# Routed-expert stage of a transformer block: one buffer and loops replaced by rings and straight-line tiles

## What was changed

The routed rows go into a ring of eight buffers, loaded six tiles ahead, with one semaphore for each buffer. The tile's three extra columns are read where they were loaded, so the copies into `tail` are gone. gb is gathered two tiles ahead into four buffers; y has six buffers; both rings lie in `xs`, so VectorE's first tile waits for the store of `xs`. The null rows are written by eight plain transfers of SyncE from a register address. The first table has 12 tiles instead of 16, the last 13 instead of 9, so 26 tiles add to `sum_dram` and 13 to `out`. The second table is filled after all scatters. All loops over tiles are written out.

```diff
-FIRST = 16
-LAST = 9
+FIRST, LAST = 12, 13
 MIDDLE = TILES - FIRST - LAST
 DIRECT = FIRST + MIDDLE
-SLOTS_Y = 4
-SPARE = 5
-PEELED = 6
+XG_RING, Y_RING, GB_RING = 8, 6, 4
+AHEAD = 6
...
-            scatters(b)[:TT] + [("table", 1), ("tile", 4)] + scatters(b)[TT:] + [("tile", 5), ("table", 2)] +
-            [("fill", e) for e in range(E)])
+            scatters(b)[:TT] + [("tile", 4)] + scatters(b)[TT:] + [("table", 1), ("fill",), ("tile", 5), ("table", 2)] +
+            [("tile", k) for k in range(6, TILES)])
...
+def loads_to(k):
+    return k // XG_RING + 1
...
-        xg = scratch(ROW)
+        xg = [scratch(ROW) for _ in range(XG_RING)]
...
-        y_rows = [sb(f"y_rows{i}", [P, D]) for i in range(SLOTS_Y)]
-        gb_rows = [sb(f"gb_rows{i}", [P, D]) for i in range(2)]
+        y_rows = [xs[:, i, :] for i in range(Y_RING)]
+        gb_rows = [xs[:, Y_RING + i, :] for i in range(GB_RING)]
...
+            def load_rows(k):
+                if k == FIRST:
+                    sp.wait_ge(table_ready, 2)
+                    for i in range(TT):
+                        sp.wait_ge(scattered[i], 16 * 2 * B)
+                    sp.wait_ge(filled, 16 * E)
+                    sp.wait_ge(null_stored, 16)
+                if k == DIRECT:
+                    sp.wait_ge(table_ready, 3)
+                if k >= XG_RING:
+                    sp.wait_ge(y_stored, 16 * (k - XG_RING + 1))
+                if k == DIRECT - 1 + XG_RING:
+                    sp.dma_start(out.rearrange("b t d -> (b t) d"), sum_dram[0:N, :]).then_inc(out_copied, 16)
+                slot = k % XG_RING
+                row = sp.value_load(table[0:1, 1, k:k + 1], min_val=0, max_val=NULL_ROW)
+                sp.dma_start(xg[slot], routed_dram[bass.ds(row, P), :]).then_inc(xg_loaded[slot], 16)
...
+                if key[0] == "fill":
+                    sp.wait_ge(fill_ready, 1)
+                    for e in range(E):
+                        row = sp.value_load(fill_i[0:1, e:e + 1], min_val=0, max_val=NULL_ROW)
+                        sp.dma_start(routed_dram[bass.ds(row, P), :], null_rows[:, :]).then_inc(filled, 16)
+                if key[0] == "tile":
+                    if key[1] == 0:
+                        sp.wait_ge(table_ready, 1)
+                        for i in range(TT):
+                            sp.wait_ge(scattered[i], 16 * 2 * (B - 1))
+                        sp.wait_ge(pv_done, 4 * GROUPS)
+                        for k in range(AHEAD):
+                            load_rows(k)
+                    if key[1] + AHEAD < TILES:
+                        load_rows(key[1] + AHEAD)
...
-            def load_rows(k, first=False):
-                row = sp.value_load(table[0:1, 1, bass.ds(k, 1)], min_val=0, max_val=NULL_ROW)
-                if not first:
-                    sp.wait_ge(tail_copied, k)
-                sp.dma_start(xg, routed_dram[bass.ds(row, P), :]).then_inc(xg_loaded, 16)
...
+            def gather_gb(k):
+                pool.wait_ge(xg_loaded[k % XG_RING], 16 * loads_to(k))
+                if k >= GB_RING:
+                    pool.wait_ge(y_copied, k - GB_RING + 1)
...
+            def store_rows(k):
                 pool.wait_ge(y_copied, k + 1)
+                if k >= 1:
                     pool.wait_ge(y_stored, 16 * k)
+                if k == DIRECT:
+                    pool.wait_ge(out_copied, 16)
...
-                    gather_gb(k, slot_of(k), k % 2)
+                        gather_gb(0)
+                        gather_gb(1)
+                    if k + 2 < TILES:
+                        gather_gb(k + 2)
                     if k >= 1:
-                        store_rows(k - 1, slot_of(k - 1), (k - 1) % SLOTS_Y, summed, first=(k == 1))
-                elif kind == "fill":
-                    e = key[1]
-                    pool.wait_ge(fill_ready, 1)
-                    pool.indirect_dma_start(
-                        out=routed_dram[:, :], out_offset=bass.IndirectOffsetOnAxis(ap=fill_i[:, e:e + 1], axis=0),
-                        in_=null_rows[:, :], in_offset=None).then_inc(filled, 16)
+                        store_rows(k - 1)
...
-            with pe.Fori(PEELED, TILES - 1, 2) as k:
-                for n in range(2):
-                    middle(k + n, (PEELED + n) % 2)
...
             def tile(k):
-                gated(k, k % 2)
+                gated(k)
                 if k + 1 < TILES:
-                    rows_out(k + 1, slot_of(k + 1), freed_by(k + 1))
+                    rows_out(k + 1)
                 if k + 2 < TILES:
-                    take_weights(k + 2, k % 2)
+                    take_weights(k + 2)
                 if k >= 1:
-                    y_out_of(k - 1)
+                    y_out(k - 1)
...
                         dve.wait_ge(table_ready, 1)
+                        dve.wait_ge(x1_stored, 16 * (B + 1))
```

More of the change, by code:

```diff
@@ L264, in build @@
         up_w = [scratch(W2).rearrange("p (c j f) -> p c j f", c=2, j=DK) for _ in range(2)]
-        tail = [scratch(3) for _ in range(SLOTS_Y + SPARE)]
         xs = sb("xs", [P, NT, D])
@@ L313, in build @@
         base_e = sb("base_e", [P, E])
-        part_base = sb("part_base", [P, E])
         tags = sb("tags", [P, NT, TAGS], I32)
-        y_rows = [sb(f"y_rows{i}", [P, D]) for i in range(SLOTS_Y)]
-        gb_rows = [sb(f"gb_rows{i}", [P, D]) for i in range(2)]
+        y_rows = [xs[:, i, :] for i in range(Y_RING)]
+        gb_rows = [xs[:, Y_RING + i, :] for i in range(GB_RING)]
         null_rows = sb("null_rows", [P, ROW])
-        fill_f = sb("fill_f", [P, E])
-        fill_i = sb("fill_i", [P, E], I32)
+        fill_f = sb("fill_f", [1, E])
+        fill_i = sb("fill_i", [1, E], I32)
         count_f = sb("count_f", [1, E])
@@ L328, in build @@
         skipped = sb("skipped", [1, E])
[L329 to L332, removed]
+        tile_no = sb("tile_no", [1, MIDDLE])
+        tab_a = sb("tab_a", [1, MIDDLE, E])
+        tab_b = sb("tab_b", [1, MIDDLE, E])
+        tab_v = sb("tab_v", [1, 4, MIDDLE])
         table = sb("table", [1, 2, TILES], I32)
@@ L395, in build @@
         pool_step = sem("pool_step")
-        xg_loaded = sem("xg_loaded")
+        xg_loaded = [sem(f"xg_loaded{i}") for i in range(XG_RING)]
         xg_turned = sem("xg_turned")
@@ L400, in build @@
         up_w_ready = sem("up_w_ready")
-        tail_copied = sem("tail_copied")
         gate_mm = sem("gate_mm")
@@ L408, in build @@
         y_stored = sem("y_stored")
-        store_turn = sem("store_turn")
-        gather_turn = sem("gather_turn")
         gb_stored = sem("gb_stored")
-        gb_loaded = [sem(f"gb_loaded{i}") for i in range(2)]
+        gb_loaded = [sem(f"gb_loaded{i}") for i in range(GB_RING)]
         x1_stored = sem("x1_stored")
@@ L416, in build @@
         STEPS = attention_steps()
-        IDENT_MADE, CAUSAL_MADE, V0_MADE, NULL_MADE, V1_MADE, CONSTS = 2, 4, 5, 6, 7, 16
+        IDENT_MADE, CAUSAL_MADE, V0_MADE, NULL_MADE, V1_MADE, CONSTS = 2, 4, 5, 6, 7, 15
         ON_ACT = ("h_cols", "values", "z_cols", "h2_cols", "router")
@@ L440, in wait_evacuated @@
             eng.wait_ge(act_evac if who == "act" else dve_evac, count)
[L442 to L450, removed]
         def stack_turn(u):
@@ L632, in late_constants @@
                                 allow_small_or_imprecise_dtypes=True))
-                const(pool.iota(part_base[:, :], pattern=[[REGION, E]], base=0, channel_multiplier=1,
-                                allow_small_or_imprecise_dtypes=True))
                 const(pool.iota(tags[:, :, 0], pattern=[[P, NT]], base=0, channel_multiplier=1))
                 const(pool.iota(tags[:, :, 1], pattern=[[1, B], [0, TT]], base=0, channel_multiplier=0))
-                const(pool.iota(tile_no[:, :], pattern=[[1, FIRST]], base=0, channel_multiplier=0,
+                const(pool.iota(tile_no[:, :], pattern=[[1, MIDDLE]], base=0, channel_multiplier=0,
                                 allow_small_or_imprecise_dtypes=True))
@@ L640, in late_constants @@
                 made(CONSTS)
-            def gather_gb(k, slot, half):
-                pool.wait_ge(tail_copied, k + 1)
-                pool.sem_inc(gather_turn, 1)
+            def gather_gb(k):
+                pool.wait_ge(xg_loaded[k % XG_RING], 16 * loads_to(k))
+                if k >= GB_RING:
+                    pool.wait_ge(y_copied, k - GB_RING + 1)
                 pool.indirect_dma_start(
-                    out=gb_rows[half][:, :], out_offset=None, in_=gb_dram[:, :],
-                    in_offset=bass.IndirectOffsetOnAxis(ap=tail[slot][:, 1:2].bitcast(I32), axis=0)).then_inc(gb_loaded[half], 16)
-            def store_rows(k, slot, turn, target, first=False):
+                    out=gb_rows[k % GB_RING], out_offset=None, in_=gb_dram[:, :],
+                    in_offset=bass.IndirectOffsetOnAxis(ap=xg[k % XG_RING][:, BATCH:BATCH + 1].bitcast(I32), axis=0)
+                ).then_inc(gb_loaded[k % GB_RING], 16)
+            def store_rows(k):
```

(125 more changed lines are left out.)

1 line of the change is left out of this document (removed).

## The program it belongs to

```python
mod = (_silu(c) @ wmod).reshape(4, 6, 1, -1)
sa, ca, ga, sb, cb, gb = ...                 # ga, gb are kept at least 0.25 in size
h = _layernorm(x) * (1 + ca) + sa
x = x + ga * attention(h)
h = _layernorm(x) * (1 + cb) + sb
probs = softmax(h @ gate_w);  topk_vals, topk_idx = top_k(probs, 2)
gate = silu(einsum('td,edf->etf', h, w1));  up = einsum('td,edf->etf', h, w3)
expert_out = einsum('etf,efd->etd', gate * up, w2)
x = x + gb * einsum('te,etd->td', combine, expert_out)   # combine: top-2 weights
```

## Baseline

| stretch, us | PE busy | granted PE clock | DVE busy | POOL busy | DMA share |
|---|---|---|---|---|---|
| 340 to 370 | 25.85 of 30 | 0.89 | 21.47 | 18.33 | 0.37 |
| 370 to 400 | 24.76 of 30 | 0.94 | 14.44 | 21.34 | 0.43 |
| 400 to 430 | 27.60 of 30 | 1.00 | 12.48 | 12.95 | 0.40 |
| 430 to 460 | 28.92 of 30 | 1.00 | 13.64 | 12.95 | 0.38 |
| 460 to 508 | 46.18 of 48 | 1.00 | 21.71 | 20.71 | 0.37 |
| 508 to 545 | 28.54 of 37 | 0.91 | 11.56 | 12.95 | 0.46 |
| 545 to 596 | 37.42 of 51 | 0.93 | 16.16 | 18.71 | 0.31 |

### One profiled run, no edit

How to read it: one execution, slowest core, us unless ns; L and a number is a source line. 1 busy time by engine, 2 the same in 40 slices (tenths; PEclk the granted TensorE clock), 3 DMA queues, 4 the chain that set the end, 5 groups by cost and what they waited for, 6 DMA issues and landing times.

```text
span 596.1 us, 10612 instructions
## 1 busy us (share of the span) xinstructions
PE 504.8 (85%) x3514; PEld 361.0 (61%) x3515; DVE 332.2 (56%) x778; ACT 179.5 (30%) x374; POOL 224.7 (38%) x244
## 2 busy tenths in 40 slices
PE   4958796999898989999865897879999999976991
PEld 1421353456554645455344887868888889876890
DVE  4458663766789668893473585443535353532430
ACT  1320253665665546657712100000010101010100
POOL 3420011112422454156083147754343535333342
PEclk9985697999999999999975997989999999997997
DMA  8399472807382465583771143443434333453331
GB/s 289 100 145 213 123 132 52 138 6 133 58 127 46 113 119 114 89 280 113 262 268 54 38 72 98 108 79 61 72 55 77 60 72 56 76 147 83 72 55 25
DMA packets 47394, 63.78 MB, mean 107 GB/s; under 512 B 5364, under 2 KB 37308, under 8 KB 47328
## 3 DMA queue, kind: packets, MB, share of 16 engines
q1 hardware_dynamic: 37952, 47.82, 34.6%
q0 software_dynamic: 9408, 15.54, 14.4%
HBM read 44.05 MB, written 21.39 MB: 110 GB/s over the span
## 4 chain that ended last, share of the span: by engine, by line
PE 41%; DMA 21%; issue 12%; DVE 10%; POOL 8%; SPq 3%; ACT 1%; DVEq 1%; POOLq 0%; ACTq 0%
PE mx L882 13%; DMA arena<-routed_dram 7%; DMA arena<-split_dram 6%; PE pv L1007 4%; PE st L892 4%; PE mx L963 4%; PE st L990 3%; SPq L522 3%; DMA split_dram<-arena 3%; DMA sum_dram<-y_rows,arena 2%; PE misc L942 2%; POOL routed_dram L725 2%; PE st L876 2%; PE mx L967 2%; DVE row_max L1302 1%
## 5 line engine op out<-in xcount | busy, mean ns | idle before, releaser
L882 PE MATMUL mx<-arena 128*128 128x128 f32 x1248 | 158.0, 282 | 9.0 <-DVE arena L1200 9.0
L882 PEld LDWEIGHTS mx<-arena 128*128 128x128 f32 x1248 | 153.7, 198 | 12.6 <-DVE arena L1200 10.8
L1302 DVE TENSOR_REDUCE row_max<-mx 128x1 f32<-128x512 f32 (+3 forms) x176 | 108.4, 637 | 45.7 <-PE mx L967 43.9
L802 ACT ACTIVATE arena<-st 128x512 f32<-128x512 f32 (+1 forms) x176 | 92.6, 555 | 56.3 <-PE st L994 53.9
L1223 DVE TENSOR_TENSOR arena<-arena,mx 128x512 f32<-128x512 f32 x39 | 26.8, 688 | 125.8 <-PE mx L882 125.6
L747 ACT ACTIVATE arena<-mx 128x512 f32<-128x512 f32 x39 | 23.3, 597 | 231.8 <-PE mx L882 231.8
L963 PE MATMUL mx<-arena 96*128 96x128 bf16 (+3 forms) x256 | 69.8, 330 | 25.5 <-DMA arena<-split_dram 20.3
L657 POOL DMA_INDIRECT sum_dram<-y_rows,arena x30 | 47.8, 1593 | 85.9 <-DVE y_rows L1213 81.6
L892 PE MATMUL st<-arena 128*128 x312 | 75.7, 386 | 4.9 <-DVE y_rows L1213 4.9
L892 PEld LDWEIGHTS st<-arena 128*128 128x128 f32 x312 | 57.3, 194 | 11.8 <-issue 5.4
L963 PEld LDWEIGHTS mx<-arena 96*128 96x128 bf16 x256 | 22.4, 103 | 67.3 <-DVE row_max L1302 28.2
(11 more groups left out here) (183 smaller groups left out, 549.2 us busy)
## 6 DMA issues: line engine op xcount, KB each, us to landing
arena<-split_dram SPq DMA_DIRECT2D x96, 128.0 KB, 6.2
arena<-w SPq DMA_DIRECT2D x24, 512.0 KB, 9.6
split_dram<-arena SPq DMA_DIRECT2D x16, 384.0 KB, 2.3
arena<-routed_dram SPq DMA_DIRECT2D x39, 129.5 KB, 2.2
xs<-x SPq DMA_DIRECT2D x4, 512.0 KB, 8.8
sum_dram<-xs SPq DMA_DIRECT2D x4, 512.0 KB, 10.3
arena<-wmod SPq DMA_DIRECT2D x3, 512.0 KB, 6.6
mods<-mod_dram SPq DMA_DIRECT2D x1, 1536.0 KB, 9.6
```

Source lines behind the costliest of these rows:

```text
L802: act.activation(probs[k][:, h0:h0 + nh, :], src, ACT.Exp).then_inc(exp_done, 1)
L882: ins = pe.matmul(bank[:, i * P:(i + 1) * P], up_w[turn][:, which, j, i * P:(i + 1) * P], xg_cols[:, j, :], start=(i == 0 and j == 0), sto ...
L1302: dve.tensor_reduce(row_max[:, u % 2, i, h0:h0 + nh], mx[f % 2][:, 0:nh * w].rearrange("p (h s) -> p h s", h=nh), AX_X, ALU.max).then_inc( ...
```

## Expected

From 325 us on TensorE was taken to set the pace, losing 29.9 us in three waits. 16.0 + 4.9 + 2 - 3 = about 20 us saved gave a forecast of 581 us, from 573 to 592.

## Measured

Faster: a run takes 5.4% less time than it did.

The changed kernel takes 568.34 us (median of 4 runs, 567.75 to 571.31) against 602.16 us (the three runs named above and a fourth of 603.55 us): ratio 0.9455, 95% interval 0.9405 to 0.9505.

What follows compares the result with a forecast made beforehand.

Steps and rivals of the forecast that it cites:

- the wait for routed rows: TensorE from 325 us on: waits for the one buffer of all routed rows, 16.0 us, removed by loads six tiles ahead.
- a wait behind the gathers of gb: TensorE waits 4.9 us behind gathers GpSimd issued late while scattering and filling; gathers two ahead and fills on SyncE remove it.
- 2 us of clock: Stalls dropped TensorE's clock, 16 matmuls after the copy taking 2.92 us instead of 1.78; some 2 us would return.
- 3 us that would come back: Head of the stage, VectorE writing weights and tables: 2 to 4 us may come back, taken as 3 in the sum.
- The store chain: GpSimd's chained stores, 4.7 us each against 5.75 us a tile, catch up the copy's 10.8 us hold within thirteen tiles.
- It would end slower if the stores needed over 6.7 us each: Stores beside loads and gathers: 39 x 6.7 = 261 us against 256, time about 607 us; chance of slower 0.05.

## Review

### Why the prediction was right in its main cause and short in its size

The main cause of the gain is that the routed rows are loaded ahead into a ring. With the loads alone put back, one in flight behind the tile before, the changed kernel took 605.89 us against 569.05 us for the whole change on the same chip, and was 1.6% (0.8 to 2.4%) slower than the kernel before; TensorE's weight loads then waited 36.4 us for routed rows, against none. That run costs somewhat too much, since the gathers of gb, issued two tiles ahead, then wait for the late loads as well. From the other side: with the rings kept and GpSimd's gathers and fills put back, the kernel took 579.03 us, still 3.0% (2.2 to 3.8%) faster than the kernel before. With the tables of before it took 569.23 us, no more than with the new ones. The old kernel with nothing but its loops written out took 602.07 us against 598.21 us, so straight-line code alone gains nothing; rings with the loops kept were not tried.

The forecast was 581 us, 573 to 592; measured were 568.34 us. It added 16.0 us for the wait for routed rows, 4.9 us for a wait behind the gathers of gb and 2 us of clock, and took off 3 us that would come back. The two traces, compared at ScalarE's first instruction of each tile, show what each term was worth:

- *The wait for routed rows was put at 16.0 us.* This is the step that failed: the wait and its cause were right, the term was too small. The 16.0 us are the idle time listed for TensorE's matmuls before the change. By the starts of the tiles, 23 steady tiles gave 10.9 us, the load that met the copy 9.0 us and the last five tiles 1.9 us, 21.9 us without the first nine tiles, where causes mix and the lead grew by another 3.2 us. The matmuls' list misses what the weight loads' list has: for the same rows these waited 22.7 us, 33 times instead of 19. The stretch over the turn of the rows takes 2.01 us undisturbed, 2.57 us with a listed gap of 0.35 us, and 2.16 us with a load that was late and no listed gap. For the same reason the 5.75 us that the text before the forecast gives as a tile's TensorE work were too many: they were added up from pieces behind such a wait, where the turn takes 0.44 us of the chain; in the flow it takes 0.22 us, and the tile 5.52 us.
- *The wait behind gb was put at 4.9 us.* Its cause was right for 4.0 us of it. The other 0.9 us is the last tile's w2 product waiting for VectorE to read the product before, which has nothing to do with gb, and it is still there. The step from the ninth to the tenth tile gave 6.2 us, since the slowed clock went with the wait. With GpSimd's gathers and fills put back, that step grew by 9.65 us.
- *2 to 4 us would come back at the tables.* They did not: TensorE waited 9.0 us for VectorE there before the change and 8.8 us after it, and the first nine tiles became 3.2 us shorter.
- *2 us from the clock.* Right: 16 matmuls behind the copy had taken 2.92 us instead of 1.78, with a granted clock of 0.62 from 541 to 545 us, and the w2 product behind the wait for gb 3.66 us instead of 1.89, with 0.57 from 390 to 394 us. That is 2.9 us, and it is contained in the 9.0 and the 6.2 us above. From 370 to 530 us the granted clock is now full.
- *The store chain would catch up within the thirteen tiles behind the copy.* It did not, and this step was wrong in its mechanism too. It rested on a store every 4.7 us against a tile every 5.75 us; measured were 4.94 us against 5.52, so twelve intervals gained 7 us on a copy that held GpSimd for 10.5 us. The stores now end the kernel: the last one goes out 4.3 us after VectorE's last instruction, and 2.4 us of the lead is lost there. The six y buffers did keep TensorE from feeling it: it had no gap between 370 and 530 us.
- *It would end slower if the stores needed over 6.7 us each.* That did not happen; the slowest interval in the chain was 5.6 us. (The stage before was 258.8 us rather than the 256 us named: the last w2 product ended at 584.1 us, not at 581.3.)

So 25.1 us (loads, with the first nine tiles) + 6.2 (gb) + 0.9 (a start that varies from run to run) - 2.4 (end) = 29.8 us, the whole difference of the two traces, where the forecast had about 20. Of the 9.9 us between them the loads make up 9.1; the other differences nearly cancel, among them the 3 us that did not come back and the 2.4 us lost at the end. The rest up to 33.8 us between the medians is that the profiled execution of the kernel before was 4 us under its median.

What stays open: why the late loads cost more within the changed kernel than they did before the change (36.8 us over the changed kernel, where the two traces give the loads some 25 us). There a load lands after 2.5 us instead of 2.2, which matches the 0.3 us that each steady tile is longer, but its cause was not tried. Nor were the gathers ahead and the fills on SyncE tried one by one, or other depths of the rings.

### What to carry to other kernels

Price a wait that comes every tile by the distance between equal instructions in consecutive tiles, undisturbed against disturbed, not by the idle time listed for the matmuls, which was some two thirds of the cost here (16.0 of 25.1 us). The waits listed for the weight loads came nearer, 22.7 us. Take an engine's floor from a stretch in which nothing waits, or say that there is none. When a buffer ring takes one wait away, work out the pace of the next chain against the new floor, not the old: here a chain that was to catch up with 4.7 us a store against 5.75 us a tile ran at 4.94 against 5.52 and did not.

### What the runs showed of the hardware

A matmul group that begins after a wait costs more than the gap listed before it: 0.21 us more for the two turns here, beside a listed gap of 0.35 us. The Trainium skill, "TensorE: Matmul & The Clock Gate", section "Step-by-step: what each phase is for", says that a matmul's drain overlaps with the next one's fill and that an isolated matmul can't hide it. The trace agrees in direction: undisturbed, the turn begins 0.16 us before the listed end of the product ahead of it, and behind a wait it can't. The profile's ends of matmuls are modelled, so the drain itself is not measured here.

Writing out the tiles on five engines took the instruction queue q8 from 18 to 29 packets and 0.29 to 0.48 MB, 0.3% of the DMA engines' span, and the changed kernel's TensorE ran from 370 to 530 us of straight-line code without a gap.

GpSimd's indirect stores to `out` take 1.6 us to issue in some tiles and up to 2.6 us in others of the changed kernel (mean 1905 ns over 13, against 1593 ns over the 26 to `sum_dram`). The cause is open; it is part of what lengthens the chain at the end, where the intervals are 4.5 to 5.6 us.
